# Layers 1 and 2 of a recommender's MLP laid between its pairwise products, and two tables' ids sent for ahead of the exchange

**Trace summary.** How to read it: one execution, slowest core, us unless ns; L and a number is a source line. 1 busy time by engine, 2 the same in 40 slices (tenths; PEclk the granted TensorE clock), 3 DMA queues, 4 the chain that set the end, 5 groups by cost and what they waited for, 6 DMA issues and landing times.

```text
span 446.9 us, 14389 instructions
## 1 busy us (share of the span) xinstructions
PE 351.0 (79%) x6258; PEld 335.2 (75%) x6258; DVE 238.4 (53%) x207; ACT 130.6 (29%) x286; POOL 250.2 (56%) x264
## 2 busy tenths in 40 slices
PE   0856576859958797799786995999786999689638
PEld 0746476859858796799676994999686998589537
DVE  4768454577405971398226861597135864483112
ACT  2424241412215132143214222243223323323202
POOL 6877777777747774277737773377727772000000
PEclk9979685959989899699959899799969899979858
DMA  7994732553224631483236632363234522330230
GB/s 192 273 254 133 141 97 62 149 132 88 69 66 126 130 82 52 116 132 90 69 89 103 137 77 67 98 135 80 67 90 105 133 76 71 82 31 1 38 67 0
DMA packets 53948, 44.71 MB, mean 100 GB/s; under 512 B 33236, under 2 KB 48081, under 8 KB 53907
## 3 DMA queue, kind: packets, MB, share of 16 engines
q1 hardware_dynamic: 45714, 27.29, 29.0%
q0 software_dynamic: 8192, 16.79, 14.3%
HBM read 38.08 MB, written 5.98 MB: 99 GB/s over the span
## 4 chain that ended last, share of the span: by engine, by line
PE 59%; DMA 12%; issue 11%; POOL 8%; SPq 6%; DVE 3%; ACT 1%; DVEq 0%; POOLq 0%
PE ring_m L362 13%; PE ring_m L363 13%; PE gram L394 12%; POOL rows L319 8%; DMA scratch<-zc 5%; DMA idb<-in_col_ids 4%; PE ring_t L374 4%; PE gram L400 3%; PE gram L401 3%; PE gram L402 3%; DVE onehot L641 3%; SPq L267 3%; PE mlp L400 2%; SPq L274 2%; DMA rows<-in_tbl,ids_all 2%
## 5 line engine op out<-in xcount | busy, mean ns | idle before, releaser
L319 POOL DMA_INDIRECT rows<-in_tbl,ids_all x256 | 249.3, 974 | 121.3 <-issue 75.0
L641 DVE TENSOR_TENSOR onehot<-idb,numbers 125x2048 fp32r<-125x2048 int32 (+1 forms) x88 | 187.0, 2139 | 121.0 <-PE ring_m L363 90.7
L362 PE MATMUL ring_m<-onehot,tab_hi 125*128 125x256 f32 x656 | 189.5, 320 | 46.0 <-DVE onehot L641 24.0
L363 PE MATMUL ring_m<-onehot,tab_lo 125*128 125x256 f32 x656 | 181.3, 308 | 0.0
L362 PEld LDWEIGHTS ring_m<-onehot,tab_hi 125*128 125x128 f32 x656 | 143.3, 218 | 47.9 <-DVE onehot L641 25.1
L363 PEld LDWEIGHTS ring_m<-onehot,tab_lo 125*128 125x128 f32 x656 | 143.1, 218 | 0.0
L394 PE MATMUL gram<-et 128*27 128x27 f32 x4096 | 54.9, 201 | 23.7 <-issue 21.8
L394 PEld LDWEIGHTS gram<-et 128*27 128x27 f32 x4096 | 46.9, 114 | 33.5 <-issue 29.7
L508 ACT COPY et<-ring_t 128x512 f32<-128x512 f32 x64 | 42.0, 657 | 75.1 <-PE ring_t L374 74.6
L374 PE MATMUL ring_t<-ident,rows 128*128 128x128 f32 x256 | 44.2, 301 | 16.6 <-DMA rows<-in_tbl,ids_all 16.6
L502 ACT COPY et<-ring_m 128x256 f32<-128x256 f32 x80 | 27.5, 403 | 88.2 <-PE ring_m L363 88.2
(11 more groups left out here) (70 smaller groups left out, 239.3 us busy)
## 6 DMA issues: line engine op xcount, KB each, us to landing
idb<-in_col_ids SPq DMA_DIRECT2D x80, 128.0 KB
scratch<-zc SPq DMA_DIRECT2D x28, 182.2 KB
stage<-in_tbl SPq DMA_DIRECT2D x10, 448.0 KB
rows<-in_tbl,ids_all POOLq DMA_INDIRECT x256
z<-scratch SPq DMA_DIRECT2D x16, 117.0 KB
dense_x<-in_r_dense_x SPq DMA_DIRECT2D x8, 128.0 KB, 2.4
z<-scratch SPq DMA_DIRECT2D x8, 104.0 KB
stage<-in_W_top SPq DMA_DIRECT2D x3, 256.0 KB
```

The lines of the kernel that those rows point to most:

```text
L319: pool.indirect_dma_start(out=rows[:, t, k, :], out_offset=None, in_=tables[f], in_offset=bass.IndirectOffsetOnAxis(ap=ids_all[:, b, t, k: ...
L362: nc.tensor.matmul(out, tab_hi[0:ROWS, FIRST[j] + k, :], chosen[:, k - c, :], start=(k == 0), stop=False)
L363: last = nc.tensor.matmul(out, tab_lo[0:ROWS, FIRST[j] + k, :], chosen[:, k - c, :], start=False, stop=(k == CHUNKS[j] - 1))
L641: nc.vector.tensor_tensor(unit_slots(i).rearrange("p n (s r) -> p n s r", r=WIDE), ids, row, ALU.is_equal).then_inc(onehot_ready, 1)
```

**Old kernel.**

| what | value |
|---|---|
| median of three runs | 447.41 us (445.79 to 449.51) |
| the profiled execution | 448.7 us, span 446.9 us |
| mean granted TensorE clock | 0.878 |
| TensorE busy, matmuls | 351.0 us (79%) |
| VectorE busy | 238.4 us (53%) |
| ScalarE busy | 130.6 us (29%) |
| GpSimd busy | 250.2 us (56%) |
| chain that ended last | PE 59%, DMA 12%, issue 11%, POOL 8% |
| first picks of three blocks in the chain | 182.0, 279.9 (two blocks later) and 327.1 us |
| a turn of four transposes in the chain | 0.44 us |
| from 280 to 327 us (one block) | TensorE busy 42.48 us, clock 0.90 |
| from 232 to 280 us (one block) | TensorE busy 38.97 us, clock 0.93 |

**Reference program.**

```python
e = jnp.stack([tbl_0[ids[:, 0]], ..., tbl_25[ids[:, 25]]], axis=1)
combined = jnp.concatenate([e, r_dense_x[:, None, :]], axis=1)
z = jnp.einsum('bfd,bgd->bfg', combined, combined)[:, _TRIU_I, _TRIU_J]
h = jnp.concatenate([z, r_dense_x], axis=1)          # 479
h = jnp.maximum(h @ W_top1 + b_top1, 0.0)            # 512
h = jnp.maximum(h @ W_top2 + b_top2, 0.0)            # 256
y = h @ W_top3                                       # 1
```

**Modification.** Layer 1 of the block before leaves steps 6 to 9. Products are issued in eight halves instead of four groups, each of 32 samples and so 32 matmuls, and the four units of layer 1 and the two of layer 2 stand between them. Layer 1's results go to the banks of the picks instead of those of the products, and layer 3's to the bank of layer 2. Transposes take turns at steps 1, 3, 5, 7, 8 and 9, and two come among the products. The remainders of z are made ahead of the last table's compare, those of h1 after all compares. In the DMA queue the ids of tables 5 and 6 of the next block go ahead of the exchange, and those of 7 to 9 behind it.

```diff
-        l3_bank = ring_m[0][0:1, :]
+        l3_bank = mlp[0:1, :]
...
         def l1_out(b, o):
-            banks = [*gram, *ring_t] if last_block(b) else [*gram, *gram]
+            banks = [ring_m[1], ring_m[0], *(ring_t if last_block(b) else (ring_m[1], ring_m[0]))]
             return banks[o][:, 0:C]
...
-        L1_STEP, Z_STEP = 6, 5
-        TURNS = {1: (0, 0), 2: (0, 1), 3: (0, 2), 4: (0, 3), 5: (1, 0), 6: (1, 1), 7: (1, 2), 8: (1, 3)}
+        Z_STEP = 6
+        TURNS = {1: (0, 0), 3: (0, 1), 5: (0, 2), 7: (0, 3), 8: (1, 0), 9: (1, 1)}
...
-            early_idb(1)
-            next_dense(1)
-            exchange(0)
-            with sp.Fori(1, NB - 1) as b:
-                late_idb(b)
+            def block_transfers(b):
                 early_idb(b + 1)
+                late_idb(b + 1, (IDB, IDB + 1))
                 next_dense(b + 1)
                 exchange(b)
-                store_y(b - 1)
-            late_idb(NB - 1)
+                if not early(b, 1):
+                    store_y(b - 1)
+                late_idb(b + 1, range(IDB + 2, NT))
+
+            block_transfers(0)
+            with sp.Fori(1, NB - 1) as b:
+                block_transfers(b)
...
-            def products(b, t, u):
...
+            def products(b, t, u, half):
...
-                for k in range(GS):
+                for k in range(half * GS // 2, (half + 1) * GS // 2):
                     for q in range(Q):
                         s = q * G + GS * u + k
                         one = et[:, t, s // 2, :, s % 2]
                         last = nc.tensor.matmul(gram[u][32 * q:32 * q + F, k * F:(k + 1) * F],
                                                 one, one[:, 0:F], start=True, stop=True)
-                last.then_inc(products_ready, 1)
+                if half == 1:
+                    last.then_inc(products_ready, 1)
...
-                if o >= 2 and i == 0 and not last_block(b):
-
-                    pe.wait_ge(h1_lo_ready, b * L1_UNITS + o - 1)
+                if i == 0 and not last_block(b):
+                    if o < 2:
+
+                        pe.wait_ge(picked_copied, (b + 1) * PAIR + PAIR - 1 + o)
+                    else:
+
+                        pe.wait_ge(h1_lo_ready, b * L1_UNITS + o - 1)
...
+                def layer1_unit(o):
+                    for i in range(ZC + 1) if behind else ():
+                        layer1(b - 1, o, i)
+
                 for j in range(STEPS):
                     if j in TURNS:
                         transpose_rows(b, *TURNS[j])
                     pick_rows(b, j)
-                    if behind and j >= L1_STEP:
-                        if j == L1_STEP:
-                            wait_for_layer1(b - 1)
-                        for i in range(ZC + 1):
-                            layer1(b - 1, j - L1_STEP, i)
-                products(b, 0, 0)
                 if behind:
-                    layer2(b - 1)
-                products(b, 0, 1)
-                products(b, 1, 0)
+                    wait_for_layer1(b - 1)
+                layer1_unit(0)
+                products(b, 0, 0, 0)
+                layer1_unit(1)
+                transpose_rows(b, 1, 2)
+                products(b, 0, 0, 1)
+                layer1_unit(2)
+                transpose_rows(b, 1, 3)
+                products(b, 0, 1, 0)
+                layer1_unit(3)
+                products(b, 0, 1, 1)
+                if behind:
+                    layer2(b - 1, [0])
+                products(b, 1, 0, 0)
+                if behind:
+                    layer2(b - 1, [1])
+                products(b, 1, 0, 1)
+                products(b, 1, 1, 0)
+                products(b, 1, 1, 1)
                 if behind:
                     layer3(b - 1)
-                products(b, 1, 1)
...
             def finish(b):
                 behind = not early(b, 1)
                 if behind:
-                    relu1(b - 1, L1_UNITS - 1)
-                    round_dense(b)
+                    relu1(b - 1, 0)
+                    relu1(b - 1, 1)
+                copy_transposed(b, 1, 2)
                 copy_products(b, 0, 0)
                 if behind:
+                    relu1(b - 1, 2)
+                copy_transposed(b, 1, 3)
+                if behind:
+                    relu1(b - 1, 3)
+                    round_dense(b)
+                copy_products(b, 0, 1)
+                if behind:
                     relu2(b - 1)
-                copy_products(b, 0, 1)
                 copy_products(b, 1, 0)
+                copy_products(b, 1, 1)
                 if behind:
                     copy_y(b - 1)
-                copy_products(b, 1, 1)
...
             def rest_of_block(b, ahead):
                 for j in range(2, NT):
-                    compare_table(b, j)
-                    if j == L1_STEP:
+                    if j == NT - 1:
                         for k in range(ZC):
                             z_rest(b - 1, k)
-                    if j >= L1_STEP + 2:
-                        h1_rest(b - 1, j - L1_STEP - 2)
+                    compare_table(b, j)
                 if ahead:
                     compare_table(b + 1, 0)
-                h1_rest(b - 1, 2)
-                if ahead:
                     compare_table(b + 1, 1)
-                h1_rest(b - 1, 3)
+                for o in range(L1_UNITS):
+                    h1_rest(b - 1, o)
                 dense_rest(b)
                 layer3_terms(b - 1)
```

More of the change, by code:

```diff
@@ L115, in l2_out @@
             if last_block(b):
-                return [ring_m[1], mlp][o][:, 0:C]
+                return gram[o][:, 0:C]
             return mlp[:, o * C:(o + 1) * C]
@@ L282, in early_idb, with late_idb @@
                     load_idb(b, j)
-            def late_idb(b):
-                for j in range(IDB, NT):
+            def late_idb(b, tables_):
+                for j in tables_:
                     sp.wait_ge(onehot_ready, b * NU + UNITS_UPTO[j - IDB])
@@ L344, in pick_rows @@
                     pe.wait_ge(picked_copied, b * PAIR)
-                if j == 0 and not early(b, 2):
-                    pe.wait_ge(y_ready, b - 1)
                 if j % 2 == 0 and j >= 4:
@@ L376, in transpose_rows @@
                 last.then_inc(rows_transposed, 1)
-            def products(b, t, u):
[L379 to L389, removed]
-                for k in range(GS):
+            def products(b, t, u, half):
+                if half == 0:
+                    pe.wait_ge(transposed_copied, transposed(b, t))
+                    if (t, u) == (0, 0):
+                        pe.wait_ge(picked_copied, (b + 1) * PAIR)
+                        pe.wait_ge(dense_copied, b + 1)
+                    if t == 1:
+                        pe.wait_ge(products_copied, g_use(b, 0, u) + 1)
+                    elif not early(b, 1):
+                        pe.wait_ge(products_copied, g_use(b - 1, 1, u) + 1)
+                for k in range(half * GS // 2, (half + 1) * GS // 2):
                     for q in range(Q):
@@ L408, in wait_for_layer1 @@
                 pe.wait_ge(dense_lo_ready, b + 1)
-                pe.wait_ge(products_copied, (b + 1) * TL * GU)
             def layer1(b, o, i):
@@ L423, in layer1, with layer2 @@
                     last.then_inc(l1_full, 1)
-            def layer2(b):
-                terms = [(o, i) for o in range(H2 // P) for i in range(H1 // P)]
+            def layer2(b, units):
+                terms = [(o, i) for o in units for i in range(H1 // P)]
                 if last_block(b):
+                    pe.wait_ge(products_copied, NB * TL * GU)
                     terms.sort(key=lambda term: term[1])
-                elif not early(b, 1):
-                    pe.wait_ge(h2_ready, b * L2_UNITS)
+                elif units[0] == 0 and not early(b, 1):
+                    pe.wait_ge(y_ready, b)
                 for o, i in terms:
@@ L490, in _ @@
                     layer1(NB - 1, o, i)
-            layer2(NB - 1)
+            layer2(NB - 1, [0, 1])
             layer3(NB - 1)
@@ L579, in step @@
             def step(b, j):
-                behind = not early(b, 1)
-                if j > L1_STEP and behind:
-                    relu1(b - 1, j - L1_STEP - 1)
                 if j == 2:
@@ L586, in step @@
                     copy_transposed(b, *TURNS[j])
-                if j == Z_STEP and behind:
+                if j == Z_STEP and not early(b, 1):
                     round_z(b - 1)
```

**Effect.** Faster: a run takes 7.7% less time than it did.

The kernel after takes 414.34 us in the median (411.54 to 422.41), beside 448.46 us for the kernel before in the same comparison: a ratio of 0.9227, 95% interval 0.9146 to 0.9307. The run of 422.41 us was in a slower state, and the ratio leaves it out.

The account below looks back on a forecast made before the run. TensorE sets the pace, busy some 41 of about 48 us a loop block. Per block 3.5 (layers between) plus 1.3 (early ids) less 1.8 (picks) is 3 us, over six blocks 18 us: 429 us, range 415 to 444.

Parts of the forecast that it names:

- The early ids: Ids of tables 5 and 6 ahead of the exchange: a gain of 2 us in four blocks of six, 1.3 a block.
- the remaining wait: One-hot wait in the loop: 2 to 3 us left of a wait that was 4 to 5.5 us.
- the 13.5 forecast: VectorE's compares bring table 7 up at about 13.5 us, its ids behind the exchange about 16 us after block start.
- Laying the layers between the products: Layer-1 and layer-2 products between the halves: 2.5 us a block of "issue" back and 1 us of clock.
- its own row: Profile row the prediction cited: TensorE waits 7.2 us on "issue" among the products in the 270 us of the loop.
- The picks' loss of layer 1: Picks lose the layer-1 work that hid VectorE; with z's remainders ahead of the last compare, costs 1 to 2 us a block.
- The startup: Start of the kernel: 84 us, said to stay as it was.
- a gain of 3 us: Net gain per block: 3.5 plus 1.3 less 1.8 us, taken over six blocks as 18 us.
- The prediction's strongest case for a slower kernel: In the loop, "issue" stays whole; compares and table 7's late ids cost 1.5 us a block net: 456 us; slower 0.08.

**Why the prediction was right in direction and too small in size.**

The main cause of the measured gain is the place of the ids of tables 5 and 6 in the DMA queue of SyncE. With them ahead of the exchange and nothing else changed the kernel before went from 447.5 to 417.1 us; with them alone put back behind the exchange the changed kernel went from 414.3 to 445.1 us, the time of before. All the rest of the change moves the time by 3 us, from 417.1 to 414.3, which the intervals of the two ratios (0.926 to 0.945 and 0.915 to 0.931) do not tell apart. With the early ids and block 0's new turns, and the layers left where they were, the kernel took 413.5 us: the new place of the layers, the larger part of the edit, earned nothing net.

**The early ids were priced at 8 us; they bring 28 to 30.** This is the step that failed, together with the startup and the last block, which were put at nothing. The prediction took 2 us off a wait in four blocks of six, since tables compared later would then run into the ids that still come behind the exchange. Three things were wrong in it:

- It went by four of five waits, 17.5 us of 24.0, in the stretch from 130 to 400 us. The fifth and longest, 6.5 us at 94.1 us, lies ahead of it, and one of the four, 5.6 us at 392.2 us, lies in the last block, which the sum left out. That the loop has a wait in four of its six blocks was right by luck.
- It charged the remaining wait to the early ids, though it belongs to the other half of the change. In the old order the early ids leave no wait for one-hots behind the startup, because the compare of table 7 starts 16.4 to 17.4 us after a block's first pick. In the changed kernel it could start after 13.6 to 14.9 us in the loop blocks where it waits, near the 13.5 forecast, and VectorE waits 11.1 us in all for ids, up to 2.8 us at a time. Two things bring it forward: the remainders of z, 1.0 us, no longer stand ahead of it, and in two loop blocks the first 2 us of picks run at a granted clock of 1.00, where with the old order and the early ids they ran at 0.50 (0.67 in the first loop block). Layer 1 in steps 6 to 9 has no part in it, since the slot of table 7 comes free after step 5. Against the new order with late ids, the early ones took the loop's one-hot waits from 24.6 to 8.1 us.
- It did not price the clock behind a wait for one-hots. After a wait of 4.0 us at 341.4 us the granted clock was 0.65 and 0.78 of full speed in the next two windows of 3 us. Behind all five waits it was 0.50 to 0.73 in the mean of 6 us. With the waits gone TensorE's busy time behind the startup was 5.4 us shorter, on top of 23.1 us less idle time; the loop and the last block together were 28.5 us shorter.

**Laying the layers between the products was priced at 21 us (3.5 a block); it brings 3 to 5.** The mechanism was right: with the layers in rows instead, the gaps among the products went from 11.4 to 22.3 us. The size was not. The prediction took back 2.5 us of gaps in each of six blocks, 15 us, and its own row had only 7.2 us of them. The whole loop had 12.0 us, in three of its six blocks, and 3.6 stayed. And the time differs by less than the gaps, 419.5 us for 414.3: laid between, the waits for one-hots are 3.3 us longer and the busy time 4.6 us. The stall where a loop block starts, 3.9 to 5.4 us in two blocks of six, stayed in every kernel.

**The picks' loss of layer 1 was priced at 1 to 2 us a block, 11 us; it costs 8.** The size was near. With the early ids in both and layer 1 moved behind the steps in one, 417.1 us became 425.0. The prediction had it all as waits for VectorE; the profiles show 5.5 us more of waits for one-hots and 4.8 us more of busy time, whose cause is open.

**The startup was taken for 84 us and said to stay; it was 75.1 us, by the first pick of the second block, and became 9.2 us shorter.** Its 16.6 us of waits for rows still being gathered stood in the profile of before, and the new turns apply to block 0 too. With block 0's turns alone put back the kernel took 421.9 us instead of 414.3.

**The last block was left out of the sum.** "Six blocks" of a gain of 3 us was near to what the six loop blocks gained, 3.4 each. But the last block runs the same code and had a one-hot wait of 5.6 us: from its first pick to the end the time fell by 6.0 us.

So the forecast's 3 us a block came out nearly right by luck, by two errors against each other. Early ids alone made the loop 22.3 us shorter where 8 were forecast; the rest of the change made it 1.8 us longer (277.2 to 279.0) where 10 us of gain were forecast. What is missing from the forecast of 18 us, some 15, is the startup (9.2) and the last block (6.0). **The prediction's strongest case for a slower kernel**, "issue" whole and the late ids of table 7 dearer than what the early ones return, did not happen: "issue" among the products fell from 21.8 to 11.4 us, and the loop's one-hot waits from 18.4 to 8.1.

The gaps themselves show their origin. These are the products of block 0 of the kernel before, where nothing stands between them (start, us, what, idle time before):

```profile
61.92 1.94 PE L394 MATMUL gram<-et 128*27 128x27 f32 x144 [0.79 <-issue]
65.44 1.93 PE L394 MATMUL gram<-et 128*27 128x27 f32 x128 [1.58 <-issue]
69.30 2.07 PE L394 MATMUL gram<-et 128*27 128x27 f32 x127 [1.93 <-issue]
73.16 1.87 PE L394 MATMUL gram<-et 128*27 128x27 f32 x113 [1.79 <-issue]
```

A gap comes after every 128 or so matmuls, each of them with a weight load, so after every 256 instructions. The profile page of the kernel before counts 36 packets and 0.59 MB in queue q8, "instruction": 16.4 KB a packet. The times of these packets settle what "issue" is here: leaving out the first gap of block 0 (0.8 us), which no packet ends, each gap of 0.6 us or more among the products, 13 in the kernel before and 7 in the kernel after, ends 1.2 to 1.5 us after such a packet has landed. So TensorE waits for its instructions. The Trainium skill's page "Runtime: NRT & Kernel Launch", section "Instruction fetch mechanics", says that instructions come in blocks of 16 KiB, 256 instructions, and calls the cost of crossing one mostly hidden. The trace agrees on the size of the block; it was not hidden where instructions are this short, at 1.6 to 1.9 us a block.

The same packets show which blocks fetch. In the kernel before 6 land in the first loop block, none in the second up to the stall that follows it, 9 from that stall to the end of the third, none in the fourth, 9 from the stall that follows it to the end of the fifth, and none in the sixth. All gaps among the products in the loop, and both stalls at a block's start, belong to the blocks that fetch; the first stall runs from 176.7 to 182.0 us, and two packets are under way in it from 177.4 to 179.6 us. This is why laying matmuls between can help only three blocks of the loop. The same section of the Trainium skill says that a taken branch out of the fetched blocks stalls the engine; the trace agrees for the two starts with a stall. What decides which turn of the loop fetches again is open.

**What to carry to other kernels.**

Where one engine's DMA queue serves two purposes in order, look for a small transfer that is needed soon and stands behind a long chain of waits; move it ahead, and ask which of its kind is the next to come late. Price a wait of TensorE by its length plus the time lost at the lower clock behind it, here 23.1 plus 5.4 us, and count it in every block, the first and the last too. Before a gap called "issue" is priced in every turn of a loop, look in which turns the instruction queue moves packets at all: here it was three of six. When a change has two halves, price each in the order of work in which it would run alone: here the early ids alone left no wait, and the new order brought the compare of table 7 forward to where its ids had not landed.

**What the runs showed of the hardware that was not expected.**

Behind each of five waits of TensorE of 3.5 to 6.5 us the mean granted clock of the next 6 us was 0.50 to 0.73, and with these 24.0 us of waits gone the loop and the last block were 28.5 us shorter. Short matmuls ran out of instructions after every 128 matmul records, for 0.6 to 2.8 us, until 1.2 to 1.5 us after the next 16.4 KB packet of the instruction queue had landed in the kernels before and after; dense matmuls laid between them took half of these gaps away (22.3 to 11.4 us), but only 5.1 us of the time. In a hardware loop of six turns the instruction queue moved packets in three and none at all in the other three, in the kernel before and in the kernel after.
